# Recurrence scan: solving calls on 64 rows, values summed by TensorE, preparation spread anew; experts: turning and affinity in one call

**Profiler page.** How to read it: one execution, slowest core, us unless ns; L and a number is a source line. 1 busy time by engine, 2 the same in 40 slices (tenths; PEclk the granted TensorE clock), 3 DMA queues, 4 the chain that set the end, 5 groups by cost and what they waited for, 6 DMA issues and landing times. The chain is left out here.

```text
span 3480.6 us, 77107 instructions
## 1 busy us (share of the span) xinstructions
PE 2428.4 (70%) x33266; PEld 1517.3 (44%) x33267; DVE 1779.4 (51%) x2420; ACT 1149.3 (33%) x1553; POOL 377.9 (11%) x243
## 2 busy tenths in 40 slices
PE   5753277787758886188883993566666558777998
PEld 2322166676334445155662452444444433443443
DVE  4771622177437661311115337888888635675122
ACT  3652122443435652033331552111111124344232
POOL 1772000000002220300004000000000000232000
PEclk9875588797879995599996996556565569898999
DMA  3224244100100005100002333111110031000000
GB/s 118 78 86 127 50 98 98 57 1 1 48 18 1 0 1 194 65 29 29 27 27 61 123 145 103 36 42 42 41 41 16 18 106 37 4 0 1 12 12 24
DMA packets 192265, 175.64 MB, mean 50 GB/s; under 512 B 26736, under 2 KB 162496, under 8 KB 191456
## 3 DMA queue, kind: packets, MB, share of 16 engines
q1 hardware_dynamic: 188896, 162.79, 15.1%
q0 software_dynamic: 3072, 8.39, 0.8%
HBM read 101.90 MB, written 69.21 MB: 49 GB/s over the span
## 5 line engine op out<-in xcount | busy, mean ns | idle before, releaser
L437 PE MATMUL recB_ps_scan<-recB_R,recB_ZT 32*32 32x16 f32 x8192 | 110.3, 228 | 166.6 <-DVE recB_R L625 118.0
L1806 PE MATMUL moeC_ps_h<-moe_W,top_x_stream 128*128 x320 | 150.0, 612 | 44.4 <-ACT top_x_stream L1857 44.4
L437 PEld LDWEIGHTS recB_ps_scan<-recB_R,recB_ZT 32*32 32x32 f32 x8192 | 101.7, 155 | 174.3 <-issue 168.5
L1905 DVE TENSOR_TENSOR top_x_stream<-moeC_ps_y,top_x_stream 128x256 f32<-128x256 f32 x40 | 17.0, 425 | 287.6 <-PE moeC_ps_y L1825 287.6
L401 PE MATMUL recB_ps_e<-recB_prod,recB_pick_head 128*32 128x224 f32 (+7 forms) x2048 | 128.4, 416 | 49.3 <-DVE recB_prod L581 40.8
L581 DVE TENSOR_TENSOR recB_prod<-recB_aq,recB_decayed 128x1920 f32<-128x1920 f32 (+14 forms) x120 | 147.9, 1232 | 21.7 <-PE recB_ps_e L401 10.0
L1825 PE MATMUL moeC_ps_y<-moe_W,top_x_stream 128*128 x640 | 146.4, 382 | 2.6 <-ACT top_x_stream L1870 2.6
L533 ACT ACTIVATE recB_U<-recB_ps_scan 128x256 f32<-128x256 f32 x64 | 24.6, 384 | 361.0 <-PE recB_ps_scan L437 361.0
L1825 PEld LDWEIGHTS moeC_ps_y<-moe_W,top_x_stream 128*128 128x128 f32 x640 | 122.7, 192 | 36.5 <-issue 21.5
L3061 PE MATMUL ffn_ps_h<-top_x_stream,later_w_fc 128*128 (+1 forms) x256 | 115.3, 605 | 5.0 <-ACTq L3100 5.0
L401 PEld LDWEIGHTS recB_ps_e<-recB_prod,recB_pick_head 128*32 128x32 f32 x2048 | 76.0, 159 | 85.2 <-issue 66.5
(11 more groups left out here) (498 smaller groups left out, 5666.2 us busy)
## 6 DMA issues: line engine op xcount, KB each, us to landing
moe_W<-in_L_ffn_w SPq DMA_DIRECT2D x16, 1024.0 KB
sorted_in<-top_zeros SPq DMA_DIRECT2D x1, 5120.0 KB, 27.8
top_x_stream<-sorted_in SPq DMA_DIRECT2D x40, 128.0 KB, 2.1
sorted_out<-top_x_stream SPq DMA_DIRECT2D x40, 128.0 KB, 1.7
top_x_stream<-in_x SPq DMA_DIRECT2D x1, 4096.0 KB
del_vb<-delA_vb SPq DMA_DIRECT2D x8, 512.0 KB, 2.7
del_q<-delA_y_q SPq DMA_DIRECT2D x8, 512.0 KB, 3.5
del_k<-delA_y_k SPq DMA_DIRECT2D x8, 512.0 KB, 4.3
```

Source lines behind the costliest of these rows:

```text
L437: mm = nc.tensor.matmul(ps_U[rows32(b), a, 64 * e + HD * i:64 * e + HD * i + HD], ZT[rows32(2 * odd + a), c // 2, :, 16 * e + 4 * i + b], ...
L1806: mm = nc.tensor.matmul(ps_h[q][:, 512 * n:512 * n + 512], rowsT[:, q, c, :], W1[:, ds(e, 1), c, 512 * n:512 * n + 512].rearrange("p e f - ...
```

**Old kernel.**

- time, median of 3 runs: 3487.4 us (3478.19 to 3490.81)
- profiled execution, its own time: 3482.38 us
- its span in the profile: 3480.6 us, 77107 instructions
- mean granted TensorE clock: 0.801 of full speed
- TensorE matmul: 2428.4 us busy, 70%
- TensorE weight load: 1517.3 us, 44%
- VectorE: 1779.4 us, 51%
- ScalarE: 1149.3 us, 33%
- GpSimd: 377.9 us, 11%
- solving calls (line 437): x8192, 110.3 us busy
- copies of U (line 533): 361.0 us idle before them, waiting for TensorE

**Task.**

```python
def L1_attn(x, ...):                     # 16 heads of 16 channels
    q = silu(x @ Wq); k = l2_norm(silu(x @ Wk)); v = x @ Wv
    gk = log_sigmoid(x @ Wf1 @ Wf2)
    a = k * -sigmoid(x @ Wgamma)[..., None] * exp(gk)
    def step(S, inp):                    # 1024 steps, 4 batches
        qt, kt, vt, at, gkt = inp
        S = S * exp(gkt)[..., None]
        sab = einsum('bhk,bhkv->bhv', at, S)
        S = S + kt[..., None] * (sab[..., None, :] + vt[..., None, :])
        return S, einsum('bhk,bhkv->bhv', qt, S)
    ...

def L0_ffn(x, centroids, ...):           # 8 experts, 4096 tokens
    aff = x @ centroids.T
    assign = argmax(aff, axis=1)
    xs = x[argsort(assign)]
    alpha = sigmoid(aff of the chosen expert)
    h = layernorm(xs, ln_g[e], ln_b[e])  # e: the token's expert
    ye = xs + relu(h @ w1[e].T + b1[e]) @ w2[e].T + b2[e]
    return unsort(alpha * ye + (1 - alpha) * xs)
```

**Modification.** In the scan, R now holds both channel halves on 64 rows, each half's values in its own columns and zeros in the others, so one solving call takes both halves. TensorE places the values into PSUM with calls against the identity, the reads of the state accumulate onto them, and ScalarE copies the sum to R in two halves, where VectorE added before. The running prefix of the decays and the product with it are gone: decays carry one more column, which leaves the prefix times a and q in the product tiles, and ScalarE copies it from there into AQ; VectorE makes only the last token's. The work for the next unit is put into other chunks. In moeA, one call per 128 x 128 block multiplies X with the identity and the centroids side by side, straight from X; ScalarE copies the turned part, VectorE the affinities of each channel half, and the loops are written out. In moeB some VectorE and ScalarE steps change their order.

```diff
-        V = pair("V", [P, VC // 2, BATCH, P])
-        R = pb.sb("R", [P, BATCH, 2, 4, HD])
+        V = pair("V", [P, VC, BATCH, C2, 2 * HD])
+        R = pb.sb("R", [P, 4, BATCH, C2, 2 * HD])
...
-        PRODUCTS_A = (range(0, 1), range(3, 4), range(6, 7), range(10, 12), NONE, NONE, NONE, NONE)
-        PRODUCTS_B = (range(1, 3), range(4, 6), range(7, 10), range(12, 16), NONE, NONE, NONE, NONE)
-        PREFIX_A = (NONE, NONE, NONE, NONE, range(8, 16), NONE, NONE, NONE)
-        PREFIX_B = (NONE, NONE, NONE, range(1, 8), NONE, NONE, NONE, NONE)
-        KEYS_B = (NONE, NONE, NONE, NONE, range(0, 2), range(2, 5), range(5, 8), NONE)
-        COLUMNS_A = (NONE, NONE, NONE, NONE, NONE, range(3, 5), range(9, 11), NONE)
-        COLUMNS_B = (NONE, NONE, NONE, NONE, range(0, 3), range(5, 9), range(11, 16), NONE)
-        TURNS_A = (NONE, NONE, NONE, NONE, NONE, NONE, NONE, range(0, 2))
-        TURNS_B = (NONE, NONE, NONE, NONE, NONE, NONE, NONE, range(2, 4))
+        PRODUCTS_A = (range(0, 1), range(3, 4), range(5, 6), range(8, 10), NONE, NONE, NONE, NONE)
+        PRODUCTS_B = (range(1, 3), range(4, 5), range(6, 8), range(10, 12), range(12, 16), NONE, NONE, NONE)
+        KEYS_READ = (NONE, NONE, NONE, NONE, NONE, range(0, 1), range(3, 4), range(6, 7))
+        KEYS_SOLVE = (NONE, NONE, NONE, NONE, NONE, range(1, 3), range(4, 6), range(7, 8))
+        COLUMNS = (NONE, NONE, NONE, NONE, NONE, range(0, 7), range(7, 13), range(13, 16))
+        TURNS = (NONE, NONE, NONE, NONE, NONE, NONE, NONE, range(0, 4))
...
+            def values(n, banks):
+                y = n // VC
+                pe.wait_ge(values_loaded[y % 2], 16 * 16 * (y // 2 + 1))
+                for a in range(C2):
+                    for i in banks:
+                        nc.tensor.matmul(ps_R[rows32(2 * (n % 2) + a), i, :].rearrange("p (b a d) -> p a b d", b=BATCH, a=C2)[:, a], ident[rows16(i), rows32(i)],
+                                         V[y % 2][rows16(i), n % VC, :, a, :], start=True, stop=False)
...
             def read_state(n):
+                values(n, range(4))
+                for h in range(2):
+                    for b in range(BATCH):
+                        for a in range(C2):
+                            for i in range(2 * h, 2 * h + 2):
+                                mm = nc.tensor.matmul(ps_R[rows32(2 * odd + a), i, 64 * b + 32 * a:64 * b + 32 * a + 32], AQ[g % 2][rows32(i), (C2 * b + a) * CU + c, :, :].rearrange("p x t -> p (x t)"),
+                                                      S[rows32(i), :, b, a, :], start=False, stop=(b == BATCH - 1))
+                    mm.then_inc(r_psum, 1)
...
             def solve(n):
-                pe.wait_ge(r_done, n + 1)
-                for e in range(2):
-                    for i in range(4):
-                        for b in range(BATCH):
-                            for a in range(C2):
-                                mm = nc.tensor.matmul(ps_U[rows32(b), a, 64 * e + HD * i:64 * e + HD * i + HD], ZT[rows32(2 * odd + a), c // 2, :, 16 * e + 4 * i + b],
-                                                      R[rows32(2 * odd + a), b, e, i, :], start=True, stop=True)
+                for h in range(2):
+                    pe.wait_ge(r_done, 2 * n + h + 1)
+                    for i in range(2 * h, 2 * h + 2):
+                        for e in range(2):
+                            for b in range(BATCH):
+                                mm = nc.tensor.matmul(ps_U[rows32(b), e, :].rearrange("p (a i v) -> p i a v", a=C2, i=4)[:, i], ZT[here, c // 2, :, 16 * e + 4 * i + b],
+                                                      R[here, i, b, :, HD * e:HD * e + HD], start=True, stop=True)
...
                 read_state(n)
+                if more:
+                    for x in KEYS_READ[c]:
+                        keys_by_token(g + 1, x)
                 solve(n)
                 if more:
+                    for x in KEYS_SOLVE[c]:
+                        keys_by_token(g + 1, x)
                     for d in PRODUCTS_A[c]:
                         if d % 2:
                             grams(g + 1, d - 1)
...
+            def decayed_reads(g, d0):                      # ScalarE
+                n = CH * g + d0
+                act.wait_ge(prod_done, n + 2)
...
+                nc.scalar.activation(out, two, ACT.Copy).then_inc(aq_part, 1)
+
+            def reads(n):
...
+                for h in range(2):
+                    act.wait_ge(r_psum, 2 * n + h + 1)
+                    nc.scalar.activation(R[here, 2 * h:2 * h + 2].rearrange("p i b a d -> p i (b a d)"), ps_R[here, 2 * h:2 * h + 2], ACT.Copy).then_inc(r_done, 1)
...
-            def decay_reads(g):                            # VectorE
...
-                nc.vector.tensor_tensor(AQ[g % 2][:].rearrange("p h x t -> p x h t"), both(aq_in[g % 2][:]),
-                                        prefix[g % 2][:].unsqueeze(1).to_broadcast([P, 2, HB * CU, CH]), ALU.mult).then_inc(aq_done, 1)
+            def whole_decay(g):
...
+                nc.vector.tensor_tensor(end[q][:], decayed[:, :, 0], tokens(f_in[q][:])[:, :, CH - 1], ALU.mult).then_inc(end_done, 1)
+                dve.wait_ge(end_done, g + 1)
+                nc.vector.tensor_tensor(AQ[q][:].rearrange("p h x t -> p x h t")[:, :, :, CH - 1], both(aq_in[q][:])[:, :, :, CH - 1],
+                                        end[q][:].unsqueeze(1).to_broadcast([P, 2, HB * CU]), ALU.mult).then_inc(aq_done, 1)
...
-            def add_values(n):
...
-                nc.vector.tensor_tensor(R[here].rearrange("p b e i v -> p i (b e) v"), ps_R[here].rearrange("p i (w v) -> p i w v", v=HD),
-                                        V[y % 2][here, n % VC // 2].rearrange("p b (e i v) -> p i (b e) v", e=2, v=HD), ALU.add).then_inc(r_done, 1)
```

The expert part:

```diff
-                        nc.scalar.activation(XS, X[:, :, ds(n * NT, NT)], ACT.Copy).then_inc(staged, 1)
...
-                                nc.tensor.transpose(ps_x[h][:, k, P * c:P * c + P], XS[:, c, P * k:P * k + P], ident[:])
...
-                                mm = nc.tensor.matmul(ps_aff[:, ds(n * TC + k, 1), :].rearrange("p k e -> p (k e)"),
-                                                      XS[:, c, P * k:P * k + P], cent[:, c, :],
-                                                      start=(c == 0), stop=(c == C2 - 1))
...
+                for n in range(TILES):
+                    if n >= 2:
+                        pe.wait_ge(copied, n - 1)
+                        pe.wait_ge(aff_read, n - 1)
+                    for q in range(TC * C2):
+                        k, c = divmod(q, C2)
+                        s, v = divmod(q, SLOTS)
+                        mm = nc.tensor.matmul(ps_x[n % 2][:, s, WIDE * v:WIDE * v + WIDE], X[:, c, NT * n + P * k:NT * n + P * k + P], turner[:, c, :],
+                                              start=True, stop=True)
+                    mm.then_inc(turned, 1)
...
-                for j in range(CH):
-                    nc.vector.bn_aggr(MV[:, j, :], stats[:, j, :])
```

More of the change, by code:

```diff
@@ L261, in recurrence_stage @@
         aq_in = pair("aq", [P, 2, HB, UT])
-        decayed = pb.sb("decayed", [P, HB * CU, CH])
-        prod = pb.sb("prod", [P, 4, 2, HB, PAIRS, 2, CH])
-        prefix = pair("prefix", [P, HB * CU, CH])
+        decayed = pb.sb("decayed", [P, HB * CU, 1 + CH])
+        prod = pb.sb("prod", [P, 4, 2, HB, PAIRS, 2, 1 + CH])
+        end = pair("end", [P, HB * CU])
         AQ = pair("AQ", [P, HB * CU, 2, CH])
@@ L400, in grams @@
                         for a in range(C2):
[L401 removed]
+                            mm = nc.tensor.matmul(out[rows32(2 * odd + a)], pick_head[:, b, :], two[:, :, C2 * b + a, :, odd, 1:1 + CH - d],
                                                   start=(b == 0), stop=(b == BATCH - 1))
@@ L491, in edges @@
                 act.wait_ge(planes_loaded[q], LOADS * (g // 2 + 1))
-                if g >= 2:
-                    act.wait_ge(ds_done, CU * (g - 1))
-                    act.wait_ge(aq_done, g - 1)
+                if g:
+                    act.wait_ge(end_done, g)
                 tokens = lambda ap: ap.rearrange("p h (c t) -> p (h c) t", t=CH)
-                nc.scalar.activation(decayed[:, :, CH - 1:CH], tokens(k_in[q][:])[:, :, CH - 1:CH], ACT.Copy).then_inc(edge_done, 1)
-                nc.scalar.activation(prefix[q][:, :, 0:1], tokens(f_in[q][:])[:, :, 0:1], ACT.Copy).then_inc(edge_done, 1)
+                nc.scalar.activation(decayed[:, :, CH:CH + 1], tokens(k_in[q][:])[:, :, CH - 1:CH], ACT.Copy).then_inc(edge_done, 1)
+                nc.scalar.activation(decayed[:, :, 0:1], tokens(f_in[q][:])[:, :, 0:1], ACT.Copy).then_inc(edge_done, 1)
+            def decayed_reads(g, d0):
+                n = CH * g + d0
+                act.wait_ge(prod_done, n + 2)
+                if g >= 2 and d0 == 0:
+                    act.wait_ge(r_psum, 2 * CU * (g - 1))
+                first = 1 if d0 == 0 else 0
```

(100 more changed lines are left out.)

109 lines of the change are left out of this document (53 added, 56 removed).

**Outcome.** Change in run time: -3.1%.

The changed kernel took 3371.52 us, the median of four runs (3371.23 to 3379.0), beside 3482.8 us for the kernel before (3474.96 to 3490.81). The ratio is 0.9686, with a 95% interval of 0.9657 to 0.9714. The profiled spans differ by 111.1 us (3480.6 and 3369.5 us).

A forecast was written before the change was run, and what follows sets the result against it. The prediction took VectorE to bound the scan before its last unit. Gains of 70 + 13 + 5 + 24 = 112 us, taken as 105, gave 3382 us, 8 times in 10 between 3345 and 3430.

The forecast's parts named there:

- the scan is bound by VectorE before the last unit: Scan, units before the last: VectorE, busy 70.5 us of 80, sets the time; 81 us taken per unit of eight chunks.
- The last eight chunks: Last unit of the scan, without preparation: about 1.6 us gained per chunk, 13 us.
- The idle time: Solving path in a chunk: 4.15 us, 2.16 idle; half the calls should need about 1 us plus some idle time.
- 7 units of 10 us: Scan before the last unit: each unit falls from 81 to about 71 us, 70 us gained in all.
- 9 us less VectorE work: Scan, per unit: 12.3 us of VectorE work removed, about 3 us and 0.5 us put back, about 9 us less.
- The preparation ahead of the first chunk: Before the scan's first chunk: the preparation gains about 5 us.
- The 7 us taken off the sum for new waits on ScalarE: Whole kernel: summed gain of 112 us lowered to 105 for new waits on ScalarE.
- The experts: Expert stage: calls need only 17 us, but SyncE issues weights until 1371.6 us, so about 24 us gained, not 40.
- The way to slower: Scan: state copies queue behind other ScalarE work (some 20 us per unit); units 92 us, kernel about 3525; slower 0.03.

**Why the prediction was right on the time and wrong on what bounds the scan.**

The prediction said 3382 us (3345 to 3430); measured were 3371.5 us. Its gain was 105 us, the measured one 111 us. The scan runs in 64 chunks; in the first 55 chunk steps the engines also prepare later work, in the last eight they do not.

**The step that failed: "the scan is bound by VectorE before the last unit".** It was read from VectorE's busy time, 70.5 of 80 us, and it is not so. With the old solving calls alone put back into the changed kernel (128 per chunk as the trace counts them, where the change leaves 64), VectorE kept its relief (435 us busy in the first 55 chunk steps, against 488 us before the change), and those steps took 555.2 us, where the kernel before takes 560.4 and the changed one 485.7. An engine that is 87% busy can still be paced by another. The main cause of the measured outcome is that the scan issues fewer TensorE calls: halving the solving calls is worth about 72 us of the 111 (3443.7 us without it, 3371.5 with it).

**Why the number of calls counts.** TensorE runs out of instructions. The profile shows one packet of the instruction queue for every 128 calls (256 instructions, 16 KB). When a block of 128 calls is used up before the next is there, TensorE stands still, marked "issue", for up to 2 us and more, wherever in the chunk that falls. With the old solving calls put back, 60 of the 65 idle times of TensorE over 1.05 us in the scan ended 1.2 to 1.65 us behind the end of such a packet. All idle times over 0.2 us that end so add up to 117.7 us before the change, 50.0 us after it and 123.2 us with the old solving put back. With the old solving put back, a block between two such idle times took 3.8 us (median). The last eight chunks took 65.1 us for 16 packets before, 51.7 us for 13 after, 67.6 us for 17 with the old solving, and 59.1 us for 15 with 32 calls per chunk added whose results nobody reads. These added calls lie mostly beside a ScalarE copy and lengthen the chain by about 0.2 us per chunk, 13 us in all, and still cost the kernel 29 us. The Trainium skill, in Advanced Engine Details and Errata, section ISA Cache, says that a cache line holds 16 KB, 256 instructions, and that there are only two lines (its size for TensorE is given as larger). The size of the block agrees with this trace: 256 instructions to a packet.

**The idle time was seen and half counted.** The prediction priced the solving at 4.15 us, "2.16 of them an idle time that no other engine explains", and hoped to save "some of" it. The execution changed little: about 1.85 us for 128 calls, 1.44 us for 64 over twice the rows and columns (1 us had been estimated). In the last eight chunks TensorE stood idle 35.3 us before and 19.0 us after, 16.3 us less, while the chunks became 13.4 us shorter: all of the saving is idle time. Asking at which calls it comes (at the ends of blocks of 128) would have given the rule.

**Sizes that came out.** VectorE lost 55.9 us in 55 steps, 8.1 us per unit of eight chunks, where 9 were forecast. The 55 steps gained 74.7 us where 7 units of 10 us were forecast. That this came near is luck: the 10 us per unit came from 9 us less VectorE work, and with the old solving calls put back that relief and the other changes gained only 5.2 us in these steps. The last eight chunks gained 13.4 us where 13 were forecast. VectorE is the second limit, and a real one once the calls are fewer: with 52 us of additions that nobody reads, which bring its load back nearly to that of before, the changed kernel took 3395.9 us, 24 us of the gain lost. The preparation ahead of the first chunk gained 3.2 us (5 forecast). The 7 us taken off the sum for new waits on ScalarE were not lost there (see below); about as much was lost elsewhere, 5.6 us of it behind the scan, where the prediction had no term.

**The experts.** The prediction said that 17 us of computing would be reached but only 24 us gained, because the stage closes when SyncE has issued the last weights. That is what the trace shows: calls from 1331.15 us for 17.51 us, computing done at 1352.7 us, the last weights issued at 1370.6 us, the next stage at 1371.47 us, 24.6 us gained up to the first expert product. With the expert part alone changed the kernel took 3449.8 us beside 3478.5 us.

**The way to slower.** The prediction's strongest way to a slower kernel had ScalarE stand in the way of the chain, with its copies queued behind other work. Its busy time doubled in the first 55 steps (83.3 to 173.5 us of 485.7), but the solving calls waited only 17.5 us in all for its copies, where they had waited 86.6 us for VectorE's additions. It did not come about. TensorE's waits ahead of the solving calls in those steps, before and then after (us in total, times, longest):

```profile
PE recB_ps_scan L437 <- DVE recB_R L625: 86.6, 55, 2.7
```
```profile
PE recB_ps_scan L450 <- ACT recB_R L530: 17.5, 33, 0.8
```

**The spread.** With the preparation spread over the chunks as before the change, the changed kernel took 3366.2 us, no slower than 3371.5. The new spread brought nothing that can be measured.

**What to carry to other kernels.**

Count the instructions of a stretch of small matmuls before looking at busy shares. Here the last eight chunks of the scan took 29 to 32 ns per call in the five kernels compared, for 14.5 to 20 ns of execution. Between the old solving calls and the merged ones TensorE's busy time there differs by 2.2 us, and the chunks by 15.9 us. An idle time marked "issue" whose distances are multiples of a fixed number of calls, at places that drift from chunk to chunk, is the sign; the packets of the instruction queue confirm it. A second limit close behind, here VectorE, then decides how much of the saving stays: in the 55 steps before the last eight chunks, fewer calls gained 50 us at VectorE's old load and 70 us at the new one. Both were needed for the 75 us.

**What the runs showed that was not expected.**

- The stall is a matter of delay and not of bandwidth: in the changed kernel's last eight chunks all traffic was 19 GB/s, and the instruction queue took 1.8% of the 16 engines, which is 1.15 us of packet time for each 3.98 us.
- 5.6 us were given back behind the scan: the closing of the recurrence, whose code did not change, took 6 us more, and the rest a little less. From the last new state to its last layer norm pass 136 us before and 142 us after. Mean granted clock, before and then after:

```profile
2815.70:2952.20 136.50, 109.17 (x280) 48.29 (x280) 74.91 (x70) 62.88 (x68) 0.37 (x1) 0.90 0.25 81
...
2930.00:2940.00 10.00, 8.73 (x19) 3.94 (x20) 4.78 (x5) 6.24 (x8) 0.00 (x0) 0.83 0.00 0
```
```profile
2699.00:2841.60 142.60, 114.82 (x280) 50.11 (x280) 74.94 (x70) 62.88 (x68) 0.37 (x1) 0.87 0.24 77
...
2804.00:2814.00 10.00, 10.00 (x26) 4.30 (x24) 6.54 (x7) 4.29 (x5) 0.00 (x0) 1.00 0.00 0
2814.00:2824.00 10.00, 8.66 (x16) 3.68 (x16) 4.79 (x5) 6.68 (x8) 0.00 (x0) 0.68 0.00 0
2824.00:2834.00 10.00, 6.51 (x11) 2.20 (x9) 3.36 (x3) 0.88 (x1) 0.00 (x0) 0.81 0.00 0
```

The same 280 calls take 5.7 us more of TensorE's time. The granted clock was full, the 2.4 GHz level, while TensorE was busy throughout (2804 to 2814 us), and fell to a mean of 0.68 between 2814 and 2824 us, a mix of the 2.4 and 1.2 GHz levels; before, the corresponding 10 us had 0.83. Why it falls further after the change was not tried.
